# Second attention: queries on partitions, one fp32 score matrix, weights normalised and turned by a diagonal

## The edit

The rotated queries and keys are turned once, in fp32, four 128x128 pieces of a tile together (`turn1`). Scores are made once, with queries on partitions, in fp32: the two heads of a pair lie on the lower and the upper 64 rows (`score1`). The maximum is taken from the score slots (`max1`), the exponential reads the same slot with the maximum as its bias and sums each row (`exp1`). The inverse sums are multiplied into an identity (`diag1`), and a product with that diagonal turns and normalises the weights at once (`turnp1`), which ScalarE and VectorE copy out of PSUM. The value products then give the transposed heads directly, which are split out of `pv` (`heads1`, `heads1_lo`). The steps `hi1`, `lo1`, `neg1`, `shift1`, `sum1`, `out1` are gone. `ORDER` is a new list, in the earlier stages too. Left out below are that list, the buffers' and semaphores' names, and two waits of GpSimd.

```diff
--- before.py
+++ after.py
...
@@ -158,15 +157,9 @@
     if name == "v1":
         return [(("v1", b), "act")]
     if name == "turn1":
-        return [((w, tiles[i]), "act") for w in ("q1T", "k1T0", "k1T1")]
-    if name == "max1":
...
+        return [(("T1", tiles[i]), "act")]
+    if name == "turnp1":
+        return [(("P1", b, i, 0), "act"), (("P1", b, i, 1), "dve")]
     if name == "proj1":
         return [(("po", b), "dve")]
     return []
...
@@ -284,10 +277,12 @@
         w2_hi = kstk[:, 1, 0:8, :]
         w2_lo = kstk[:, 1, 8:16, :]
         gelu_u = ps[:, 0:2].rearrange("p c a b n -> p (c a b n)").rearrange("p (s n) -> p s n", s=4)
-        k1 = kstk[:, 0, :, :].rearrange("p (s w h) n -> p s w h n", s=2, w=2)
-        q1 = kstk[:, 1, 0:8, :].rearrange("p (s h) n -> p s h n", s=2)
-        stk1 = stack_flat[:, :, 0:12 * P]\
-            .rearrange("p t (g n) -> p t g n", g=12)
+        turned1 = (gam[:, :, 0:C],
+                   vs[:, 0:2].rearrange("p s t h d -> p (s t) (h d)")[:, :, C:2 * C])
+        weights_q = (ps[:, 2], ps[:, 3])
+        weights_k = (ps[:, 0:2].rearrange("p s i k n -> p s (i k) n"),
+                     stage_b[:, :].rearrange("p (k h n) -> p k h n", k=TB, h=H1))
+        diag = o_raw[:, :, :].rearrange("p s (h n) -> p s h n", h=H1)
         v1 = vs[:, :, :, :, :].rearrange("p s t h d -> p s t (h d)")[:, :, :, 0:C]
 
         psx = ctx.enter_context(nc.psum_tensor("psx", [P, 2, 2, TB, L], F32))
...
@@ -733,50 +725,48 @@
                 if name == "v1":
                     act.wait_ge(*full(("v1", b)))
                     if b >= 3:
-                        act.wait_ge(pv_full, 16 + 2 * (b - 3) + 2)
+                        act.wait_ge(pv_full, 4 * B + b - 2)
                     a.activation(v1[:, b % 3, :, :], bank(("v1", b)).rearrange("p (t n) -> p t n", t=TB), ACT.Copy)\
                      .then_inc(ring_act, 1)
-                if name == "hi1":
-
...
                 if name == "turn1":
                     t = TB * b + i_
-                    tok = slice(i_ * P, i_ * P + P)
+                    act.wait_ge(*full(("T1", t)))
                     if i_ == 0:
-                        act.wait_ge(*full(("f2", B - 1)))
+                        if b == 0:
+                            act.wait_ge(x2_ready, B)
                         if b >= 2:
                             act.wait_ge(s_full, PAIRS * B + 2 * (b - 1))
-                    for i, w in enumerate(("q1T", "k1T0", "k1T1")):
-                        act.wait_ge(*full((w, t)))
...
+                    a.activation(turned1[b % 2][:, :, i_ * P:i_ * P + P], bank(("T1", t)).rearrange("p (c n) -> p c n", c=4),
+                                 ACT.Copy).then_inc(ring_act, 1)
+                if name == "exp1":
+                    m = 2 * b + i_
+                    act.wait_ge(max1_ready, m + 1)
+                    if m >= 2:
+                        act.wait_ge(*full(("P1", (m - 2) // 2, m % 2, 1)))
+                        act.wait_ge(diag_ready, m - 1)
+                    n = PAIRS * B + m
+                    for i in range(2):
+                        for f in range(FC):
+                            ins = a.activation(weights_q[m % 2][:, i, f, :], psx[:, n % 2, i, f, :], ACT.Exp,
+                                               bias=nm1[:, m % 2, 2 * i + f:2 * i + f + 1],
+                                               accum_out=sums1[:, m % 2, 2 * i + f:2 * i + f + 1])
+                    ins.then_inc(exp_done, 1)
+                if name == "turnp1":
+                    key = ("P1", b, i_, 0)
+                    act.wait_ge(*full(key))
+                    if b >= 2:
+                        act.wait_ge(pv_full, 4 * B + b - 1)
+                    elif b == 1:
+                        act.wait_ge(w_lo_p, 4)
+                    else:
                         act.wait_ge(h_lo_ready, B * HC // 2)
-                    exps(n, 4 * B + 2 * (b - 2) + 2 if b >= 2 else 4 * B)
-                if name == "sum1":
...
+                    a.activation(weights_k[b % 2][:, 0, :, i_ * P:i_ * P + P], bank(key).rearrange("p (h n) -> p h n", h=H1),
+                                 ACT.Copy).then_inc(ring_act, 1)
                 if name == "heads1":
-                    take_heads(("aT1", b), ("pj", B - 1) if b == 0 else ("po", b - 1))
+                    act.wait_ge(pv_full, 4 * B + b + 1)
+                    act.wait_ge(*full(("pj", B - 1) if b == 0 else ("po", b - 1)))
+                    a.activation(at_hi[:, :, :], pv[:, :].rearrange("p (f n) -> p f n", f=FC), ACT.Copy)\
+                     .then_inc(heads1_hi, 1)
 
 
         @block.tensor
@@ -1029,82 +1019,50 @@
                         v_products(2, b, ("v1", b))
                     if name == "turn1":
                         t = TB * b + i_
-                        pe.wait_ge(stk1_hi, t + 1)
-                        pe.wait_ge(stk1_lo, t + 1)
...
+                        dst = claim(("T1", t))
+                        pe.wait_ge(rope_done, t + 1)
+                        transposes(dst, [qn[:, t % TB, c * P:(c + 1) * P] for c in range(4)]).then_inc(ring_full, 1)
                     if name == "score1":
                         n = PAIRS * B + 2 * b + i_
                         pe.wait_ge(exp_done, n - 1)
-                        if i_ == 0:
-                            pe.wait_ge(*emptied(("shT1", b)))
-                            pe.wait_ge(const_ready, 4)
+                        pe.wait_ge(*emptied(("T1", TB * b + 1)))
+                        pe.wait_ge(mask_ready, 1)
+                        dst = psx[:, n % 2]
                         for i in range(2):
-                            h = 2 * i_ + i
-                            for kc in range(TB):
...
+                            mm(dst[:, i], ident_b[:, :], mask_add[:, b, i_:i_ + 1, :].to_broadcast([P, FC, L]),
+                               start=True, stop=False)
+                        for f in range(FC):
+                            for i in range(2):
+                                dims = slice(D1 * i, D1 * i + D1)
+                                last = mm(dst[:, i, f, :], turned1[b % 2][dims, f, i_ * P:i_ * P + P],
+                                          turned1[b % 2][dims, 2 + f, :], start=False, stop=(f == FC - 1))
                         last.then_inc(s_full, 1)
-                    if name == "sum1":
-
-                        first = PAIRS * B + 2 * b
-                        pe.wait_ge(pv_taken, 2 * B + 2 * b)
-                        pe.wait_ge(exp_done, first + 2)
+                    if name == "turnp1":
+                        m = 2 * b + i_
+                        pe.wait_ge(exp_done, PAIRS * B + m + 1)
+                        pe.wait_ge(diag_ready, m + 1)
                         for kc in range(TB):
+                            dst = claim(("P1", b, i_, kc))
                             for h in range(H1):
-                                last = mm(pv[32 * h:32 * h + 32, 0:L], ones[:, :], ps[:, (first + h // 2) % 4, h % 2, kc, :],
-                                          start=(kc == 0), stop=(kc == TB - 1))
-                        last.then_inc(pv_full, 1)
+                                last = mm(dst[:, h * P:(h + 1) * P], weights_q[m % 2][:, h % 2, h // 2, kc * P:(kc + 1) * P],
+                                          diag[:, m % 2, h, :], start=True, stop=True)
+                            last.then_inc(ring_full, 1)
                     if name == "value1":
 
-                        first = PAIRS * B + 2 * b
                         pe.wait_ge(*emptied(("v1", b)))
-                        pe.wait_ge(pv_taken, 2 * B + 2 * b + 1)
-                        for hp in range(2):
+                        pe.wait_ge(pv_taken, 2 * B)
+                        if b >= 1:
+                            pe.wait_ge(at_ready, B + b)
+                        for kc in range(TB):
+                            pe.wait_ge(*emptied(("P1", b, TB - 1, kc)))
+                        for f in range(FC):
                             for kc in range(TB):
                                 for i in range(2):
-                                    h = 2 * hp + i
-                                    last = mm(pv[64 * i:64 * i + 64, hp * L:(hp + 1) * L],
-                                              v1[:, b % 3, kc, h * D1:(h + 1) * D1],
-                                              ps[:, (first + hp) % 4, i, kc, :], start=(kc == 0), stop=(kc == TB - 1))
+                                    h = 2 * f + i
+                                    last = mm(pv[D1 * i:D1 * i + D1, f * L:(f + 1) * L],
+                                              v1[:, b % 3, kc, h * D1:(h + 1) * D1], weights_k[b % 2][:, kc, h, :],
+                                              start=(kc == 0), stop=(kc == TB - 1))
                         last.then_inc(pv_full, 1)
-                    if name == "out1":
-                        dst = claim(("sT1", b))
...
                     if name == "proj1":
```

(160 more changed lines are left out.)

91 lines of the change are left out of this document (4 added, 87 removed).

## The computation

```python
ada = cond @ norm_w.T + 1.0
h = _rms_norm(x, ada[:, None, :], EPS_NORM)
qkv = (h @ qkv_w.T).reshape(n, l, 3, N_HEADS, D_HEAD)
q, k, v = jnp.transpose(qkv, (2, 0, 3, 1, 4))
q, k = _scale_for_cosine_sim(q, k, scale[:, None, None], EPS_COS)
q, k = _rope(q, k)
scores = jnp.einsum('bhle,bhme->bhlm', q, k)
scores = jnp.where(mask, scores, NEG_INF)
attn = jax.nn.softmax(scores, axis=-1)
o = jnp.einsum('bhlm,bhme->bhle', attn, v)
o = jnp.transpose(o, (0, 2, 1, 3)).reshape(n, l, d)
return o @ out_w.T + skip
```

## Where the time went without the edit

| what | us |
|---|---|
| time, median of 3 runs | 290.06 (289.78 to 291.6) |
| the profiled execution's own time | 290.29 |
| its span | 287.8 |
| PE busy (share of the span) | 253.5 (88%) |
| PE weight loads | 206.5 (72%) |
| DVE busy | 208.3 (72%) |
| ACT busy | 164.5 (57%) |
| POOL busy | 118.2 (41%) |

### Profiler output for the unedited kernel

The page is one execution under the profiler, slowest core; times in us unless marked ns, Lnnn a source line. Parts: engine busy times, 40 slices in busy tenths (PEclk is TensorE's granted clock), DMA queues, the critical chain, the costliest instruction groups (busy, mean ns, idle before and its releaser), DMA issues.

```text
span 287.8 us, 5303 instructions
## 1 busy us (share of the span) xinstructions
PE 253.5 (88%) x1934; PEld 206.5 (72%) x1934; DVE 208.3 (72%) x453; ACT 164.5 (57%) x291; POOL 118.2 (41%) x185
## 2 busy tenths in 40 slices
PE   0669897879998999999599999999899999999973
PEld 0547575537766678687499999998788778887852
DVE  4167778999985959968678869678986997926322
ACT  2110476457698999669777478804529364482440
POOL 3814856945134005169762045652553726100000
PEclk9999579999999999999999999999999999999996
DMA  5970000005300000003010000000000000100012
GB/s 156 388 215 0 3 1 0 0 1 180 118 2 6 2 3 4 0 7 110 5 36 3 0 2 0 2 0 0 3 1 3 0 0 2 39 0 2 0 36 74
DMA packets 8250, 10.13 MB, mean 35 GB/s; under 512 B 1824, under 2 KB 7072, under 8 KB 8224
## 3 DMA queue, kind: packets, MB, share of 16 engines
q1 hardware_dynamic: 8224, 9.79, 10.5%
HBM read 8.61 MB, written 1.05 MB: 34 GB/s over the span
## 4 chain that ended last, share of the span: by engine, by line
PE 61%; ACT 13%; DVE 11%; issue 8%; DMA 3%; POOL 2%; SPq 1%; ACTq 0%; DVEq 0%; POOLq 0%
PE ring L795 10%; PE ring L797 9%; PE ring L796 9%; PE ring L801 9%; PE psx L873 4%; PE ring L848 4%; DVE nm L1195 3%; PE pv L893 3%; ACT kstk L681 3%; ACT kstk L680 3%; DMA stage_a<-in_wada 2%; PE ring L1046 2%; PE psx L1070 2%; PE pv L1096 2%; ACT kstk L759 2%
## 5 line engine op out<-in xcount | busy, mean ns | idle before, releaser
L606 ACT ACTIVATE ps<-psx 128x1024 f32<-128x1024 f32 x40 | 39.4, 1027 | 16.9 <-PE psx L1075 8.5
L1195 DVE TENSOR_REDUCE nm<-ring 128x2 f32<-128x512 f32 x64 | 39.8, 683 | 2.1 <-PE ring L848 2.1
L801 PE MATMUL ring<-ident,stack 128*128 128x128 f32 x224 | 30.2, 277 | 3.6 <-ACT kstk L681 1.5
L801 PEld LDWEIGHTS ring<-ident,stack 128*128 128x128 f32 x224 | 24.3, 141 | 8.8 <-issue 4.3
L795 PE MATMUL ring<-wqkv_hi,xm_hi 128*128 128x512 f32 (+1 forms) x64 | 24.6, 385 | 4.7 <-DVE wqkv_lo L1147 4.3
L848 PE MATMUL ring<-kstk,qstk 128*128 128x512 f32 x64 | 24.2, 440 | 3.7 <-ACT kstk L681 1.6
L447 POOL TENSOR_TENSOR rstd<-ve,half_neg 128x2 f32<-128x2 f32 x12 | 9.7, 817 | 38.5 <-DVE ve L1164 25.3
L796 PE MATMUL ring<-wqkv_lo,xm_hi 128*128 128x512 f32 (+1 forms) x64 | 23.3, 363 | 0.0
L797 PE MATMUL ring<-wqkv_hi,xm_lo 128*128 128x512 f32 (+1 forms) x64 | 23.1, 361 | 0.0
L596 ACT ACTIVATE xmt<-ring,mod 128x256 f32<-128x256 f32 x16 | 8.1, 559 | 25.8 <-PE ring L801 25.8
L873 PE MATMUL psx<-qstk,kstk 128*128 128x256 f32 x128 | 20.4, 291 | 0.5 <-DMA qstk<-stage_a 0.2
(11 more groups left out here) (199 smaller groups left out, 758.2 us busy)
## 6 DMA issues: line engine op xcount, KB each, us to landing
xs<-in_x SPq DMA_DIRECT2D x4, 256.0 KB, 8.3
stage_a<-in_wada SPq DMA_DIRECT2D x4, 256.0 KB, 7.3
stage_a<-in_wfc SPq DMA_DIRECT2D x1, 1024.0 KB, 5.3
stage_b<-in_wfc SPq DMA_DIRECT2D x1, 1024.0 KB, 7.4
out<-x SPq DMA_DIRECT2D x4, 256.0 KB, 2.2
row<-in_rows SPq DMA_DIRECT2D x1, 906.0 KB, 9.3
stage_b<-in_wqkv SPq DMA_DIRECT2D x1, 768.0 KB, 7.6
stage_a<-in_wqkv SPq DMA_DIRECT2D x1, 768.0 KB, 4.5
```

What stands on the lines that cost most here:

```text
L606: a.activation(ps[:, n % 4], psx[:, n % 2], ACT.Exp).then_inc(exp_done, 1)
L801: last = nc.tensor.transpose(dst[:, i * P:(i + 1) * P], src, ident[:, :])
L1195: v.tensor_reduce(nm[:, qc, :, p], bank(key).rearrange("p (h n) -> p h n", h=2), AX.X, ALU.max, negate=True).then_inc(ring_dve, 1)
```

## On the chip

Run time went down by 7.5%.

| | before | after |
|---|---|---|
| time, median of 4 runs each | 289.92 us (288.3 to 291.6) | 268.38 us (267.56 to 269.48) |
| ratio after to before, 95% interval | | 0.9253 [0.9207, 0.9298] |
| span of the profiled execution | 287.8 us | 266.0 us |
| PE busy | 253.5 us | 232.5 us |
| DVE busy | 208.3 us | 202.7 us |

The changed kernel is 21.5 us faster. The span fell by 21.8 us and TensorE's busy time by 21.0 us. Some executions of one kernel fall in a slower state; ratios here use the fast ones alone, and so do the medians of the kernel before beside the experiments, 289.58 us in the first set and 288.67 us in the second.

A forecast was written before the change was run, and what follows sets the result against it. TensorE was taken to bound the second attention: 14.5 us per batch falling to 9.6 to 11.5, so 12 to 20 us less in all. With 3 us taken off for new waits, 277 us was expected, range 268 to 285.

The forecast's parts named there:

- Its own terms at their most favourable: Second attention: TensorE per batch falls from 14.5 us to 9.6 to 11.5; at best 4.9 us less, 20 in all.
- TensorE's work in the second attention: Second attention: TensorE is the limit, so its work taken off shortens the span; 2.9 to 4.9 us less per batch.
- The term of the waits: Second attention, above all its last batch: maximum, exponential, diagonal and turn in a row take back 3 us.
- The range for the scores: Second attention: eight fp32 scores of 256 columns take 1.9 us if the row halves overlap, 3.8 if not.
- The other terms: Second attention, TensorE per batch: weights turned by sixteen fp32 products about 3.8 us, value products 1.9, four mask products some 1.0.
- The new order of the earlier stages: Stages ahead of the second attention: their reordered steps were counted as nothing.
- The way to end slower: Second attention: eight half batches expose maximum, exponential and diagonal, 3 us each, 24 against 15 saved, 299 us; slower 0.05.

## Afterwards

### Why the forecast had the right direction and too small a gain

The forecast was 277 us (268 to 285); 268.38 us were measured, inside the range by 0.4 us. It gave a gain of 13 us and the gain was 21.5 us. Its own terms at their most favourable, 20 us less and nothing lost to waits, give 270 us, so that the range still held is in part luck: items that it had not counted, below, did the rest.

**The main cause is TensorE's work in the second attention.** One matrix of scores in place of two, 8 transposes in place of 36 per batch, and no separate sums save more than the 3.7 us that turning the weights adds: it went from 14.5 to 9.7 us per batch, 19 us in four batches. One run shows that the time follows it. With 17.4 us of redundant projection products put back on TensorE alone, and nothing else of the change undone, the kernel took 282.47 us, 14.1 us more than the changed kernel, though VectorE and ScalarE kept their lighter load. A second run, weaker, points the same way. With the products of the key remainder alone taken from the kernel before, 7.7 us by their starts, it took 284.58 us beside 289.58 us, with an interval of the ratio (0.9737 to 0.9967) that leaves the size open. The forecast's reading, that TensorE limits this part because it is busy all 10.00 us of a stretch and the chain of waits runs along it, held for the kernel before in the main.

**The term of the waits came out at nothing.** The forecast took off 3 us for waits that the row of maximum, exponentials, diagonal and turn would open. TensorE's idle time from about the end of the MLP, 198 us, to the end of the span instead fell, from 9.7 to 8.3 us. Half of this fall lies behind TensorE's last product, from the final addition to the end of the span: 4.0 us before (283.84 to 287.8) and 3.3 us after (262.72 to 266.0). Ahead of it the idle time went from 5.7 to 5.0 us. The new steps are long (maximum 1.22 us, four exponentials 0.45 us apart, diagonal 0.78 us), but two half batches are under way at once and TensorE has the values and the projection of the batch before to do meanwhile: after the last scores, at 249.0 us, it works through 10.5 us of values, projections and turning to 259.5 us with almost no pause. The old arrangement had its own row, from maxima over negation, transposition and shift back to scores, and at the end outputs and heads turned twice. When only TensorE work was taken from it, the products of the key remainder, idle time rose by 2.3 us. And with TensorE's work put back into the changed kernel, idle time was 6.5 us, 3.2 us less than in the kernel before. This points to the shorter rows on VectorE and ScalarE as what lets TensorE's saving through; by themselves they were not tried.

**The range for the scores was right, the middle of it was not.** The eight fp32 score products per batch were put at 1.9 us if the two 64-row halves run side by side and 3.8 us if not, and the forecast took about the middle of the sum, 16 us. They run side by side: four products take 1.06 us, and 1.92 us when all four use the lower half. That is 2.1 us per batch beside the 3.8 us of the other case, and it puts the saving at the upper end, 19 us against the forecast's 12 to 20. The other terms were sized well: turning the weights 3.7 us per batch against 3.8, values 1.9 against 1.9, the mask 1.0 against 1.0.

**The last projection came out dearer before than the forecast's rows showed.** In the kernel before, TensorE was busy 3.05 of the 5.40 us ahead of its last products, and while they ran the granted clock fell from 1.00 to 0.50, that is from 2.4 to 1.2 GHz; the stretch ahead, that of these products, and its last us (busy time by PE, PEld, DVE, ACT and POOL, then clock, DMA share and GB/s):
```profile
276.00:281.40 5.40, 3.05 (x24) 2.49 (x22) 1.82 (x6) 1.68 (x3) 0.00 (x0) 1.00 0.00 0
281.40:284.00 2.60, 2.34 (x12) 2.08 (x12) 0.67 (x2) 0.00 (x0) 0.00 (x0) 0.64 0.30 101
283.00:284.00 1.00, 0.80 (x4) 0.51 (x3) 0.16 (x1) 0.00 (x0) 0.00 (x0) 0.50 0.63 212
```
After the change TensorE pauses once, for 1.5 us, and the clock stays at 1.00:
```profile
259.50:261.00 1.50, 0.00 (x1) 0.01 (x1) 0.82 (x2) 0.60 (x1) 0.00 (x0) 1.00 0.00 0
261.00:262.80 1.80, 1.67 (x12) 1.48 (x12) 0.55 (x2) 0.00 (x0) 0.00 (x0) 1.00 0.22 76
```
From the first product to the addition that follows, the last projection takes 2.4 us before (281.46 to 283.84) and 1.7 us after (261.02 to 262.72). This 0.7 us is read from the two traces. It is not tied to the change: in the kernel before without the products of the key remainder, TensorE was busy just as little ahead of its last products,
```profile
271.66:277.06 5.40, 3.00 (x24) 2.52 (x23) 1.82 (x6) 1.68 (x3) 0.00 (x0) 1.00 0.00 0
```
and the clock stayed at 1.00 and the projection took 1.7 us. What made the clock fall in the one execution and not in the other is open.

**The new order of the earlier stages counts for nothing that can be measured**, as the forecast had it: the kernel before with that order took 289.61 us beside 289.58 us, ratio 1.0006 [0.9965, 1.0048].

**The way to end slower did not come about.** It had maximum, exponential and diagonal fully exposed in each of eight half batches, 24 us. The estimate of 3 us for the three steps was rather low, at some 4 us measured, but they run under other TensorE work.

In sum: 19 us from TensorE's work, 1.4 us of idle time less, 0.7 us from the last projection's clock make 21 us, against 21.8 us of span; some 0.7 us are not assigned.

What limits the changed kernel is no longer TensorE alone. With the scores' products made over all 128 rows, some 4.5 us of TensorE work came back and the time rose by only 1.0 us, to 269.41 us (2.6 us by the ratios to the kernel before). With all of them on the lower 64 rows, 6.9 us came back and the time rose by 2.9 us, to 271.26 us. Together with the 17.4 us that cost 14.1 us this says that the first 2 to 4 us of TensorE work fit into its pauses, and that what goes beyond shows in the time. From 200 to 239 us the chain of waits goes through the squares, sums and roots of the norms on GpSimd and VectorE, one batch after the other (start us, us, what):
```profile
211.11 0.61 ACT qk L724
...
212.56 1.38 POOL qn L536
...
215.58 0.70 DVE ss L1344
216.30 0.44 DVE ss L1348
...
223.39 0.23 POOL rn L540
223.71 0.70 DVE qn L1369
224.52 0.61 ACT qk L724
```
From one copy of queries and keys at 211.11 us to the next at 224.52 us it is 13.4 us, in which TensorE is filled with other work but for short gaps. A further cut of TensorE's work in this stretch would meet this loop; that was not tried.

### What to carry to other kernels

Where one engine is busy without a gap through a stage, count its work by the distance between the starts of its instructions, before and after: that sum forecast 12 to 20 us and measured 19. Before taking off a lump for new waits, look at what else the limiting engine can do while they last; here two half batches were under way, and idle time fell. A saving on the busiest engine need not come through whole when the rows of steps on the others stay as they are: taken alone, products that TensorE spent some 7 us on gave some 4.4 us of span, and another 0.7 us came from a clock that happened not to fall. And work put back on the busiest engine tells how much room it has: here the first 2 to 4 us were absorbed.

### What the runs showed of the hardware that was not expected

- fp32 products over 64 rows share the array in pairs, one on each half: eight records of 256 columns take 1.06 us, 1.92 us when all are on the lower half, and 1.73 us over all 128 rows. Pairs on both halves start 0.22 us apart, and so do single records, on one half as over all rows: a record over 64 rows costs what one over 128 costs. The 0.19 us between 1.92 and 1.73 lie in two steps between starts, each some 0.1 us longer: 0.31 us from a mask product over 128 rows to the first score product over 64 rows and 0.32 us from that to the next, where 0.22 us do when all are over 128 rows. The Trainium skill, "TensorEngine Tiling (Array Packing)", section Theoretical Speedup, gives up to two times for a dimension of at most 64; the runs agree, with 1.92 / 1.06 = 1.8 for the eight records.
- The pairs need not be neighbours in the program. With both products of the lower half ahead of both of the upper one, the eight records took 1.07 us, and they start two by two as with alternating halves, which never happens when all are on one half. The Trainium skill, "TensorE: Matmul & The Clock Gate", section The mechanism, says that matmuls keep the program's order at start and end. With that, the four records of the upper half could not start before those of the lower had started, 0.22 us apart, and 1.07 us would not come out; the measurement decides. The records do not name the rows, so which of them ran together was not read.
- Cutting an exponential into quarters costs more than the row sums do. Quarters of 256 columns with sums start 0.45 us apart, 1.8 us for 1024 columns, while exponentials of 1024 columns without sums, one behind the other, start 0.92 us apart. The GELU pieces of the MLP, also 256 columns and without sums, start 0.37 us apart, 1.5 us for four. So by estimate the sums add some 0.3 us per 1024 columns, though a record of 216 ns for the accumulator's read stands behind each quarter; quarters of an exponential without sums were not tried.
